# A graph kernel's accumulator as a ring of loaded tiles, its gather ring three times as long, its loops written out

## What was changed

`acc` shrinks to a ring of 8 tiles. The first table is built in a small buffer and stored; during the convolutions SyncE loads each self-loop tile from the table in DRAM into the ring, and in the second convolution it also stores the residual `xres`, which the attention stage loads back per batch. The space freed makes the gather ring 12 portions of 8 chunks, 96 chunks, and a portion is handed over once per half. Each half's first tile is fixed when the program is built (no register loads in VectorE), and the convolution programs of TensorE, VectorE, ScalarE and SyncE are written out for all 98 iterations. Selection matrices stay in a ring of four halves, sums in four PSUM banks.

```diff
-CPG = 4
+CPG = 8
-HALF = 2
+HALF = 1
-SLOTS = 2 * GPI
+PORTIONS = 12
+SLOTS = PORTIONS * CPG
+AR = 8
+XR = 4
...
-        acc = sb("acc", [P, TILES, D])
+        acc = sb("acc", [P, AR, D])
-        G = sb("G", [P, RING * CPH, D])
+        G = sb("G", [P, SLOTS, D])
...
+            def load_self(c, t):
+                T = t + c * TILES
+                s = T % AR if isinstance(T, int) else 0
+                sp.dma_start(row(T), (tab2 if c else tab1)[cols(t), :]).then_inc(a_in[s], 16)
...
+                for t in range(TILES + 1):
+                    if t < TILES:
+                        store_res(t)
+                        if t + XR < TILES:
+                            load_x(t + XR, LAST if t + XR == TILES - 1 else P)
+                    if t >= 1:
+                        store_x(t - 1)
+                    if t + AR < TILES:
+                        sp.wait_ge(c2_r, 16 * (t + 2))
+                        sp.wait_ge(c2_h, t + 1)
+                        load_self(1, t + AR)
...
-                    for k in range(GROUPS):
-                        s = k % SLOTS
-                        if k >= SLOTS:
-                            pool.wait_ge(g_agg, c * GROUPS + k - SLOTS + 1)
...
+                    for n in range(HALVES):
+                        H = n + c * HALVES
+                        s = H % PORTIONS
+                        if H >= PORTIONS:
+                            pool.wait_ge(g_agg, H - PORTIONS + 1)
+                        for j in range(min(CPG, C - n * CPG)):
+                            gather(G[:, s * CPG + j, :], table, idx[:, n * CPG + j:n * CPG + j + 1]).then_inc(g_in[s], 16)
...
+            def chunk(c, n, j):
+
+                H = n + c * HALVES
+                if j == 0:
+                    pe.wait_ge(g_sel, H + 1)
+                    pe.wait_ge(g_in[H % PORTIONS], landed(H))
+                    if H >= SUMS:
+                        pe.wait_ge(g_add, 2 * (H - SUMS + 1))
...
-                    iterations(pe, iteration, True)
-                    for i in range(ITERS, ITERS + 4):
-                        for j in (2, 6, 10, 12):
-                            tile_step(i, j, i % 2)
+                    for i in range(ITERS + 4):
                         for j in range(CPI):
...
+                            if i < ITERS:
+                                chunk(c, 2 * i + j // CPH, j % CPH)
...
+                for H in range(RING):
+                    select(H)
                 for c in range(2):
...
+                    for n in range(HALVES):
+                        H = n + c * HALVES
+                        at = first_tile(n)
+                        dve.wait_ge(g_agg, H + 1)
+                        if H:
+                            dve.wait_ge(g_add, 2 * H)
+                        for a, mask in enumerate((here, beyond)):
+                            T = at + a + c * TILES
+                            if at + a >= loaded:
+                                dve.wait_ge(a_in[T % AR], 16 * (T // AR + 1))
+                                loaded += 1
+                            dve.scalar_tensor_tensor(out=row(T), in0=sums[H % SUMS][:, :], scalar=mask[:, n:n + 1],
+                                                     in1=row(T), op0=ALU.mult, op1=ALU.add).then_inc(g_add, 1)
+                        if H + RING < 2 * HALVES:
+                            select(H + RING)
```

More of the change, by code:

```diff
@@ L20 @@
 P = 128
-CPG = 4
+CPG = 8
+QB = 4
 WIN = 80
@@ L136, in build_gnn @@
         win = Gf[0:WIN, 2 * FB * XW:4 * FB * XW].rearrange("p (q f w) -> p q f w", q=2, f=FB)
-        assert 2 * WIN >= DWIN and 4 * FB * XW <= RING * CPH * D and CPG <= FB <= 2 * CPG and 2 * FB <= RING * CPH
+        assert 2 * WIN >= DWIN and 4 * FB * XW <= SLOTS * D and QB <= FB <= 2 * QB
         ob = xin
@@ new lines, in build_gnn @@
+        raw_s, raw_d = part(0, RW).bitcast(I32), part(RW, RW).bitcast(I32)
+        rawf_s, rawf_d = part(2 * RW, RW), part(3 * RW, RW)
+        dstT = part(4 * RW, RW)
+        chk = part(0, 2 * CHUNKS).rearrange("p (a c) -> p a c", a=2)
+        prod = part(2 * RW, KH * 2 * D).rearrange("p (k a d) -> p k a d", k=KH, a=2)
+        over = part(0, CHUNKS)
+        drs = part(0, 3 * TILES).rearrange("p (a t) -> p a t", a=3)
+        degr = Gf[0:TILES, 3 * TILES:3 * TILES + P]
+        assert 2 * CHUNKS <= 2 * RW and KH * 3 * D <= 2 * RW and 3 * TILES + P <= RW
@@ new lines, in build_gnn @@
+        A1 = 5 * RW
+        relb = part(A1, CB // 2).bitcast(BF16)
+        iotaw = part(A1 + CB // 2, DWIN * CPH)
+        A2 = A1 + CB // 2 + DWIN * CPH
+        pidx = part(A2, 1)
+        fsum = part(A2 + 1, 8)
+        first_h, tstart = part(A2 + 9, HALVES), part(A2 + 9 + HALVES, HALVES)
+        A3 = A2 + 9 + 2 * HALVES
+        wpT = part(2 * RW + KH * 2 * D, KH * D).rearrange("p (k d) -> p k d", k=KH)
+        w1s = part(A3, KH * D).rearrange("p (k d) -> p k d", k=KH)
+        wpre = part(A3 + KH * D, KH * D).rearrange("p (k d) -> p k d", k=KH)
@@ L224, in build_gnn @@
         p_dve = sem("p_dve")
-        g_in = [sem(f"g_in{s}") for s in range(SLOTS)]
-        g_sel = [sem(f"g_sel{s}") for s in range(RING)]
+        g_in = [sem(f"g_in{s}") for s in range(PORTIONS)]
+        g_sel = sem("g_sel")
+        a_in = [sem(f"a_in{s}") for s in range(AR)]
         g_agg = sem("g_agg")
@@ L233, in build_gnn @@
         c_a = sem("c_a")
-        c1_w = sem("c1_w")
-        c2_x = sem("c2_x")
+        c1_w = [sem("c1_w0"), sem("c1_w1")]
+        c2_x = [sem(f"c2_x{s}") for s in range(XR)]
+        c2_r = sem("c2_r")
         c2_var = sem("c2_var")
@@ L253, in build_gnn @@
         w_col = sem("w_col")
+        w_step = sem("w_step")
         w_done = sem("w_done")
@@ L277, in hold, with landed, row, first_tile @@
             eng.sem_inc(s_passed[name], 1)
[L279 to L288, removed]
+        C = FULL + (REST > 0)
+        def landed(H):
+            return 16 * sum(min(CPG, C - n % HALVES * CPG) for n in range(H % PORTIONS, H + 1, PORTIONS))
         def cols(t):
             return bass.ds(t * P, P)
[L293 to L315, removed]
+        def row(T):
+            return acc[:, T % AR if isinstance(T, int) else 0, :]
+        def first_tile(n):
+            return min(max(n // 2 - (n % 2 == 0), 0), TILES - 2)
+        def due(t):
+            return 0 <= t < TILES
         @block.sync
@@ L406, in _, with store_res, load_x @@
-            with sp.If(bad == 0):
-                for c in range(2):
-                    tiles_of(c)
-            with sp.Else():
-                C = FULL + (REST > 0)
-                for c in range(2):
+            def store_res(t):
+                sp.wait_ge(c_out, t + (TILES + 2))
+                sp.dma_start(xres[cols(t), :], row(t + TILES)).then_inc(c2_r, 16)
+            def load_x(t, rows):
+                s = t % XR if isinstance(t, int) else 0
+                if rows == P:
+                    sp.dma_start(xin[:, 0, s, :], x[cols(t), :]).then_inc(c2_x[s], 16)
+                else:
+                    sp.dma_start(xin[0:rows, 0, s, :], x[t * P:t * P + rows, :]).then_inc(c2_x[s], 16)
@@ new lines, in load_self @@
+            def load_self(c, t):
+                T = t + c * TILES
+                s = T % AR if isinstance(T, int) else 0
+                sp.dma_start(row(T), (tab2 if c else tab1)[cols(t), :]).then_inc(a_in[s], 16)
+            for b in range(2):
+                sp.wait_ge(p_w[b], 16 * (BATCHES // 2))
+            with sp.If(bad == 0):
+                for t in range(AR):
+                    load_self(0, t)
+                for t in range(TILES + 2):
+                    if t + AR < TILES:
+                        sp.wait_ge(c_tmp, t + 1)
+                        load_self(0, t + AR)
+                    if t >= 2:
+                        store_tab2(t - 2)
+                for t in range(XR):
+                    load_x(t, P)
+                for t in range(AR):
+                    if t == 0:
+                        for s in range(2):
+                            sp.wait_ge(c1_w[s], 16 * (TILES // 2 + 1))
+                    sp.wait_ge(c_tmp, t + TILES - AR + 1)
+                    load_self(1, t)
+                for t in range(TILES + 1):
[5 more added lines that the diff above has]
+                        store_x(t - 1)
+                    if t + AR < TILES:
+                        sp.wait_ge(c2_r, 16 * (t + 2))
+                        sp.wait_ge(c2_h, t + 1)
+                        load_self(1, t + AR)
@@ L412, in _, with tile @@
+            with sp.Else():
+                def tile(c, t, last):
+                    sp.wait_ge(c_out, t + (c * TILES + 1))
+                    if c:
+                        sp.wait_ge(c1_w[0], 16 * (TILES + 1))
+                        sp.wait_ge(c2_r, t * 16 + 16)
+                        load_x(t, LAST if last else P)
+                    load_self(c, t)
                     with sp.Fori(0, FULL) as k:
-                        sp.wait_ge(w_dstf, k + (c * C + 1))
```

(199 more changed lines are left out.)

201 lines of the change are left out of this document (64 added, 137 removed).

## What the kernel has to compute

```python
h = relu(layernorm(x)); src, dst = edges + self loops
h = h @ W_pre + b_pre
for W, b in ((W1, b1), (W2, b2)):          # two convolutions
    m = (h @ W)[src] * (dinv[src] * dinv[dst])[:, None]
    h = relu(segment_sum(m, dst) + b)
x = x + h @ W_post + b_post
xt = (relu(layernorm(x)) @ weight).reshape(n, 4, 64)
a  = softmax(leaky_relu(xt[src] . attn_l + xt[dst] . attn_r), over heads)
out = x + broadcast(sum over heads of a[:n] * xt[dst[:n]])
```

## Baseline

| what | value |
|---|---|
| median of three runs | 5211.07 us (5207.43 to 5212.53) |
| profiled execution, its own time / span | 5210.44 us / 5208.3 us |
| TensorE matmul busy | 2880.2 us (55%) |
| VectorE busy | 1550.9 us (30%) |
| ScalarE busy | 442.6 us (8%) |
| GpSimd busy | 3260.4 us (63%) |
| DMA, gather queue / SyncE's queues | 29.0% / 5.5% of 16 engines |
| mean granted TensorE clock | 0.719 |

### Profiler output for the unedited kernel

How to read it: one execution, slowest core, us unless ns; L and a number is a source line. 1 busy time by engine, 2 the same in 40 slices (tenths; PEclk the granted TensorE clock), 3 DMA queues, 4 the chain that set the end, 5 groups by cost and what they waited for, 6 DMA issues and landing times.

```text
span 5208.3 us, 41349 instructions
## 1 busy us (share of the span) xinstructions
PE 2880.2 (55%) x10533; PEld 2135.8 (41%) x10533; DVE 1550.9 (30%) x3675; ACT 442.6 (8%) x1165; POOL 3260.4 (63%) x3237
## 2 busy tenths in 40 slices
PE   6976454455445454545554555555555545555566
PEld 4754343333334343433332443444444434443444
DVE  6554121212212121212221332323233323232348
ACT  0054000000000000000000000000000000000023
POOL 1002676776667677667666766666666666667646
PEclk7588677777777677766776777777777777777765
DMA  1023333333333333333333433434343334333334
GB/s 42 0 97 115 96 98 95 99 99 95 96 97 100 94 100 99 95 98 99 96 91 93 104 102 101 103 101 104 101 103 103 102 101 104 101 103 103 101 79 130
DMA packets 262939, 499.81 MB, mean 96 GB/s; under 512 B 74744, under 2 KB 162858, under 8 KB 262890
## 3 DMA queue, kind: packets, MB, share of 16 engines
q0 software_dynamic: 153184, 410.14, 29.0%
q1 hardware_dynamic: 109706, 89.19, 5.5%
HBM read 447.30 MB, written 51.79 MB: 96 GB/s over the span
## 4 chain that ended last, share of the span: by engine, by line
another core or an unknown queue 30%; issue 27%; PE 18%; POOL 14%; DVE 6%; ACT 2%; DMA 1%; DVEq 1%; SPq 1%; ACTq 0%
POOL G L498 14%; PE agg L771 4%; PE agg L829 4%; PE pA L725 3%; PE pD L829 3%; PE pA L829 2%; DVE stats L1022 1%; DMA G<-tab,idx 1%; PE pT L719 1%; DVE sel L1063 1%; PE pX L725 1%; DVE acc L1226 1%; ACT h L543 0%; PE pA L855 0%
## 5 line engine op out<-in xcount | busy, mean ns | idle before, releaser
L498 POOL DMA_INDIRECT G<-tab,idx x3126 | 3127.4, 1000 | 1850.3 <-issue 1369.4
L829 PE MATMUL agg<-G,sel 128*128 128x256 f32 x3136 | 985.8, 457 | 396.1 <-DMA G<-tab,idx 202.7
L829 PEld LDWEIGHTS agg<-G,sel 128*128 128x128 f32 x3136 | 704.5, 232 | 608.5 <-issue 320.3
L829 PE MATMUL pD<-G,sel 128*128 128x256 f32 x1568 | 530.1, 478 | 229.8 <-DMA G<-tab,idx 133.8
L1226 DVE SCALAR_TENSOR_TENSOR acc<-agg,here,acc 128x256 f32 x196 | 94.7, 483 | 1759.6 <-remote 1056.8
L829 PE MATMUL pA<-G,sel 128*128 128x256 f32 x1568 | 480.7, 444 | 200.2 <-issue 97.8
L829 PEld LDWEIGHTS pD<-G,sel 128*128 128x128 f32 x1568 | 371.1, 244 | 338.7 <-issue 188.5
L1063 DVE TENSOR_TENSOR sel<-rel,iota 128x1024 f32<-128x1024 f32 x396 | 482.9, 1220 | 22.5 <-issue 18.6
L829 PEld LDWEIGHTS pA<-G,sel 128*128 128x128 f32 x1568 | 346.5, 228 | 280.3 <-issue 144.3
L725 PE MATMUL pA<-Wp,xin 128*128 128x256 f32 x392 | 157.3, 541 | 377.2 <-ACT xin L592 307.7
L725 PE MATMUL pA<-W2s,xin 128*128 128x256 f32 x392 | 148.7, 518 | 290.8 <-ACT xin L592 156.9
(11 more groups left out here) (159 smaller groups left out, 2076.9 us busy)
## 6 DMA issues: line engine op xcount, KB each, us to landing
G<-tab,idx POOLq DMA_INDIRECT x3126
xtab<-xin SPq DMA_DIRECT2D x98, 130.0 KB
tab<-acc SPq DMA_DIRECT2D x14, 896.0 KB, 4.1
tab<-acc SPq DMA_DIRECT2D x98, 128.0 KB
xin<-in_x_dram SPq DMA_DIRECT2D x97, 128.0 KB
xin<-in_x_dram SPq DMA_DIRECT2D x13, 896.0 KB, 5.1
out_dram<-xin SPq DMA_DIRECT2D x13, 896.0 KB
G<-xtab SPq DMA_DIRECT2D x98, 81.2 KB
```

The lines of the kernel that those rows point to most:

```text
L498: return pool.indirect_dma_start(out=to, out_offset=None, in_=table, in_offset=bass.IndirectOffsetOnAxis(ap=index, axis=0))
L829: ins = pe.matmul(sums[s], sel[:, at, :], G[:, at, :], start=(j % CPH == 0), stop=(j % CPH == CPH - 1))
```

## Expected

The prediction took GpSimd's 3126 successive gathers to bound the kernel: 5211 us, less 413 us of waits, plus 10 us for residual loads, gave 4808 us, with 4730 to 5000 us holding it 8 times in 10.

## Timing with the edit

The kernel now needs 1.2% more time.

The changed kernel takes 5276.46 us (5235.38 to 5289.19, 8 runs) against 5210.37 us (5206.89 to 5215.89, 10 runs) before: a ratio of 1.0118, 95% interval [1.0096, 1.014], so 66 us slower by the medians. The profiled execution takes 5293.53 us, the slowest on record, and its span is 5291.6 us.

A forecast was written before the change was run, and what follows sets the result against it.

The forecast's parts named there:

- What a gather costs: GpSimd's row gathers: one that waits for nothing was put at about 1.305 us, 1.000 us busy plus 0.305 us gap.
- 428 us of waits: GpSimd's waits ahead of 173 gathers, mostly for a free ring place: at most 428 us could go, 413 us was taken off.
- The hiccup: TensorE at one matmul in 2.8 us, VectorE adding nothing for 36.5 us; the new ring's 125 us was to cover it.
- TensorE keeps up on average: In the convolutions, TensorE was held to match the gathers on average, since it waits for landed rows at other times.
- The closing stage's residual loads: In the closing attention stage, a residual load per batch was expected to add 10 us.
- The accumulator's extra traffic: Extra loads and stores on SyncE's queues, loaded for 5.5%, were to run several tiles ahead; no time was added.
- The other side: Instruction supply running short in written-out programs: 20 us more in some 75 stretches, about 5500 us; chance of slower 0.08.

## Looking back

### Why the prediction was wrong

The main cause: the waits that the longer ring was to remove are not caused by a lack of places. The changed kernel's gathers waited 363.6 us for a place with a ring of 96 chunks and 369.3 us with the ring alone put back to 32. A convolution's 1563 gathers last 2209 to 2254 us, 1.41 to 1.44 us each, with a ring of 32 chunks or 96, with loops or written-out programs, with a quarter of the chunk matmuls, with half the bytes, with or without the self-loop loads. Only where gathers were left out, or paused in the first convolution, did TensorE stay fast: with only one gather in eight issued, the same programs finished in 2620.9 us. So little was won, and the longer ring left more gathered rows to work off ahead of each next stage: the two hand-overs, from a stage's last gather to the next stage's first, grew by 90 us together, which made the kernel slower.

- **What a gather costs** (1.305 us without a wait) was nearly right: 1.014 + 0.305 us after, though the 14 ns come to 43 us over 3126 gathers.
- **That 428 us of waits would go, as the longer ring covers each hiccup of TensorE several times**, is the step that failed: the waits fell by 102 us, from 466.0 to 363.6 us, and the two convolutions got only 23 us shorter. The hiccup, one matmul in 2.8 us, was taken for an event of fixed length. In the main it lasts as long as gathers stream: by its recorded starts TensorE ran one instruction per 1.4 us from 539 us on, and sped up again at 660 us, only after the ring was full and GpSimd had stood from 648 us. The old ring filled sooner and ended the stretch sooner (534 to 559 us). In the first convolution after the change 22 of the 26 recorded stretches end while GpSimd stands or within 3 us of it. So with three times the ring the stretches grew: halves came over 20 us apart in 36 stretches with a median of 50.6 us and 2484 us in all, against 47 with 32.5 us and 1704 us before. The waits became fewer but longer: 61 of up to 17.4 us instead of 172 of up to 7.7 us.
- **That TensorE keeps up on average**, read from its waits for landed rows, failed with it: the runs point at the gathers' pauses as what lets it keep up. A pause of GpSimd after every eight gathers cut the stretches that TensorE's recorded starts show to 65 us and the gathers' waits to 19 us, though in the second convolution halves still came over 20 us apart for 940 us. But the pauses cost more than the waits they replaced (2316.0 us instead of 2229.1 us in the first convolution), and the kernel took 5311.76 us where the one before took 5201.53 us.
- **What made it slower** was missing from the sum. Gathers that run ahead leave up to 96 chunks to be worked off before the next stage may start: the hand-over between the convolutions grew from 15.9 to 61.1 us, that to the attention stage from 42.0 to 86.8 us. With the ring alone put back to 32 chunks they were 25.5 and 35.6 us, and the kernel took 5202.3 us, 1.0048 [1.0031, 1.0065] times the one before, against 1.0118 [1.0096, 1.014] for the whole change. So by these ratios, from two chips, the ring costs somewhat more than half of the loss. How long a hand-over gets varies: with the long ring and half of each row gathered, the second one took 34.5 us.
- **The closing stage's residual loads**, put at 10 us, come to 15.6 us if all of that stage's growth is theirs; no run took them out alone.
- **The accumulator's extra traffic** was rightly left at nothing much as far as tested: without 180 of its loads the kernel still took 1.016 [1.0143, 1.0177] times the one before. The residual's stores were not taken out.
- **The other side**, a slower kernel of about 5500 us, was named for the wrong reason: a shortage of instructions in written-out programs. Its price doesn't follow from its terms: 75 stretches with 20 us more each are 1500 us, which on top of 4808 us would be some 6300 us. Instruction packets of 16 KB rose from 10 to 70, yet with one gather in eight the same programs ran a half in 4.3 us. And in the slow stretch from 539 to 660 us one such packet landed, at 595.7 us and in 1.0 us, with the pace at 1.4 us before and behind it. The Trainium skill, "Runtime: NRT & Kernel Launch", section "Instruction fetch mechanics", has a program streamed in blocks of 16 KiB with the crossing mostly hidden. The run with one gather in eight agrees on the crossing; on the size the traces show 16 KB on one instruction queue (70 packets) and 8 KB on the other (76).

What stays open is the link by which a stream of gathers slows TensorE's instructions. It is not the bytes, the number of chunk matmuls or the self-loop loads. It is no backlog of the gather queue either: by the trace's DMA packets a gather's last one ended 1.47 us in the median and at most 3.8 us after GpSimd's instruction, as before the change (1.47 and 3.5 us). Nor does the clock explain it: TensorE's granted clock was 0.50 (1.2 GHz) from 545 to 655 us, in a slow stretch, and 1.00 (2.4 GHz) from 700 to 1300 us with one gather in eight, a factor of two where a half took 44.8 against 4.3 us. Whether the gathers or the rows in them count was not tested, the traces name no releaser, and in the second convolution much of the slow time remained even with steady pauses.

### What to carry to other kernels

Before a buffer is enlarged to cover a consumer's hiccup, find out what ends the hiccup: if it ends because the buffer fills and the producer stops, a larger buffer mostly makes it longer. A stage's length that stays the same when ring, work and bytes change points at its stream of issues, and the cheap test is to issue less of it. A longer ring ahead of a barrier is also a longer tail behind the last issue.

### What the runs showed of the hardware

- While GpSimd issues an indirect gather of 128 rows every 1.25 us, TensorE falls to one weight load or matmul per 1.4 us. After the change this began 22 to 47 us behind the first gather at 484.9 us: the half that TensorE started at 506.76 us was added at 532.29 us, the next two 44.1 and 44.8 us apart. TensorE's recorded starts show it only from 539.3 us on. GpSimd itself isn't slowed there. Gathering half the bytes changed nothing, and with a quarter of the chunk matmuls the pace was the same 1.4 us.
- TensorE's recorded starts can lie far ahead of results: in such a stretch a half's sum was added 87.5 us after its last matmul's recorded start. The Trainium skill, "Advanced Engine Details and Errata", section "Engine Queue Depths", gives TensorE a queue of 64 instructions; by that an estimate is 64 x 1.4 = 90 us, and the measured 87.5 us agrees. So who waits, and for how long, is better read from VectorE's adds than from TensorE's own rows.
